# GpSimd's waits in a graph network's gather loops: moved from each group's start into its middle, some of them on another engine's progress

### What is the reference?

```python
h = jnp.maximum(_layernorm(x, axis=-1), 0.0)
x = x + _L1_gnn_ref(h, edge_index, edge_type_8, ...)
#   layer 1, per relation r: h = x @ Wr;  e = leaky_relu(s[src] + d[dst]);  msg = alpha[:, None] * h[src]
h = jnp.maximum(_layernorm(x, axis=-1), 0.0)
x = x + _L2_gnn_ref(h, src, dst, ...)
#   xs = x[start]; e = sigmoid(relu(concat(xs, x[end]) @ We1) @ We2); segment_sum and segment_max of e * xs
h = jnp.maximum(_layernorm(x, axis=-1), 0.0)
x = x + _L3_gnn_ref(h, edge_index, ...)
#   xl[src], xr[dst] in 4 heads of 64; softmax over each dst; out = segment_sum(alpha * xl[src])
```

### What does the change do?

In the gathers of layers 1 to 3 the waits for a group's indices and for its free slot no longer stand ahead of that group, but inside the group before it, ahead of one of its 8 gathers. Layer 2 and 3 ask there, ahead of the third gather, also that VectorE has filled all groups before this one (filled2, filled3 at g * K). Layer 1 asks in its first 38 groups, ahead of the third gather, for 5 * g selected units of VectorE; in later groups, ahead of the sixth, for the store of the group before. Layer 0 gets a wait on the degree count in 17 of its groups. The loops of layers 2 and 3 end four groups earlier, and those four stand unrolled.

```diff
+STEP_IN = 2
-            def gather(n, table, rows, word, h):
+            def gather(n, table, rows, word, h, at, *within):
                 for k in range(K):
+                    if k == at:
+                        ready(*within)
                     pool.indirect_dma_start(...)
...
                     for k in range(K):
+                        if w >= 6 and k == STEP_IN and 0 < g - 6 * GW <= (NG + 5) // 6:
+                            ready((tallied, min(NG + 1, 6 * (g - 6 * GW))))
...
+            def following(g, s, uses):
+                return g + 1, (s + 1) % 4, (uses[0] + (1 if s == 3 else 0),)
+            def free1(g, s, uses):
+                return (ring_in[s], uses[0] * 16 + 16), *(((kept[s], uses[0] * 16),) if late(g, 4) else ())
             def gather1(g, s, uses):
-                ready((ring_in[s], uses[0] * 16 + 16), *(((kept[s], uses[0] * 16),) if late(g, 4) else ()))
-                gather("1a", tab1, g1, M_REL, s)
-            quads(pool, gather1)
+                if isinstance(g, int) and g == 0:
+                    ready(*free1(g, s, uses))
+                last = isinstance(g, int) and g == NG - 1
+                behind = (s - 1) % 4
+                stored = (kept[behind], (uses[0] - (1 if s == 0 else 0)) * 16 + 16)
+                gather("1a", tab1, g1, M_REL, s, 5, *(() if isinstance(g, int) and (g == 0 or last1(g - 1)) else (stored,)),
+                       *(() if last else free1(*following(g, s, uses))))
+            def gather1_by_units(g, s, uses):
+                if isinstance(g, int) and g == 0:
+                    ready(*free1(g, s, uses))
+                gather("1a", tab1, g1, M_REL, s, STEP_IN, (picked1, g * 5), *free1(*following(g, s, uses)))
+            TIED = 38
+            (groups 0 to 37 by gather1_by_units, 38 to 97 by gather1)
...
             def gather2(g, s, uses):
-                ready((ring_in[s], (uses[0] + past("2", s)) * 16 + 16),
-                      *(((summed2, g - 3), (made2, g - 3)) if not isinstance(g, int) or g >= 4 else ()))
-                gather("2", tab2, g2, M_SRC, s)
-            quads(pool, gather2)
+                if isinstance(g, int) and g == 0:
+                    ready(*free2(g, s, uses))
+                last = isinstance(g, int) and g == NG - 1
+                gather("2", tab2, g2, M_SRC, s, STEP_IN, (filled2, g * K), *(() if last else free2(*following(g, s, uses))))
+            quads(pool, gather2, apart=4)
...
+                gather("3a", tab3, g3, M_SRC, s, STEP_IN, (filled3, g * K), *(() if last else free3(*following(g, s, uses))))
+            quads(pool, gather3, apart=4)
```

More of the change, by code:

```diff
@@ L783, in _ @@
             ready((tab_out, 16 * (1 + 1 * NBATCH)))
+            def following(g, s, uses):
+                return g + 1, (s + 1) % 4, (uses[0] + (1 if s == 3 else 0),)
+            def free1(g, s, uses):
+                return (ring_in[s], uses[0] * 16 + 16), *(((kept[s], uses[0] * 16),) if late(g, 4) else ())
             def gather1(g, s, uses):
-                ready((ring_in[s], uses[0] * 16 + 16), *(((kept[s], uses[0] * 16),) if late(g, 4) else ()))
-                gather("1a", tab1, g1, M_REL, s)
-            quads(pool, gather1)
+                if isinstance(g, int) and g == 0:
[10 more added lines that the diff above has]
+            TIED = 38
+            for g in range(6):
+                gather1_by_units(g, g % 4, (g // 4, g // 2))
+            with pool.Fori(0, (TIED - 6) // 4) as i:
+                for u in range(4):
+                    gather1_by_units(i * 4 + (6 + u), (6 + u) % 4, (i + (6 + u) // 4, i * 2 + (6 + u) // 2))
+            with pool.Fori((TIED - 6) // 4, (NG - 10) // 4) as i:
+                for u in range(4):
+                    gather1(i * 4 + (6 + u), (6 + u) % 4, (i + (6 + u) // 4, i * 2 + (6 + u) // 2))
+            for g in range(NG - 4, NG):
+                gather1(g, g % 4, (g // 4, g // 2))
             ready((beta_out, 16), (weights_set, 1))
@@ L801, in _, with free2 @@
             hold(2, rows2, hold2)
+            def free2(g, s, uses):
+                return (ring_in[s], (uses[0] + past("2", s)) * 16 + 16), *(((summed2, g - 3), (made2, g - 3)) if late(g, 4) else ())
             def gather2(g, s, uses):
-                ready((ring_in[s], (uses[0] + past("2", s)) * 16 + 16),
-                      *(((summed2, g - 3), (made2, g - 3)) if not isinstance(g, int) or g >= 4 else ()))
-                gather("2", tab2, g2, M_SRC, s)
-            quads(pool, gather2)
+                if isinstance(g, int) and g == 0:
[3 more added lines that the diff above has]
+            quads(pool, gather2, apart=4)
             whole_segments(2, state2, 2, open_sum[:, 0:2 * D])
@@ L817, in _, with free3 @@
             hold(3, rows3, hold3)
+            def free3(g, s, uses):
+                return (ring_in[s], (uses[0] + past("3a", s)) * 16 + 16), *(((summed3, g - 3), (work3, (g - 4) * STEPS3 + READS3), (kept[s], (uses[0] + groups_at(s) - 1) * 16)) if late(g, 4) else ())
             def gather3(g, s, uses):
[L821 to L824, removed]
+                if isinstance(g, int) and g == 0:
+                    ready(*free3(g, s, uses))
+                last = isinstance(g, int) and g == NG - 1
+                gather("3a", tab3, g3, M_SRC, s, STEP_IN, (filled3, g * K), *(() if last else free3(*following(g, s, uses))))
+            quads(pool, gather3, apart=4)
             pool.wait_ge(weights_set, 2)
```

### What did one profiled run look like?

The page is one execution under the profiler, slowest core; times in us unless marked ns, Lnnn a source line. Parts: engine busy times, 40 slices in busy tenths (PEclk is TensorE's granted clock), DMA queues, the critical chain, the costliest instruction groups (busy, mean ns, idle before and its releaser), DMA issues.

```text
span 5004.6 us, 62563 instructions
## 1 busy us (share of the span) xinstructions
PE 2742.2 (55%) x10678; PEld 1353.1 (27%) x10678; DVE 3878.0 (77%) x10542; ACT 1050.3 (21%) x2428; POOL 3483.6 (70%) x3645
## 2 busy tenths in 40 slices
PE   5854257678950000054444444456777777739992
PEld 3532112237850000031111111132323333313331
DVE  8875999978999866356777777747787788889993
ACT  0000022216850155212222222220000000013331
POOL 6777777737777777777777777747777777715652
PEclk9999977779985555576767666778998988969996
DMA  9420066623222466428888888739999999929980
GB/s 354 156 85 16 1 218 237 233 84 127 52 54 52 132 202 202 119 64 290 284 281 282 287 289 282 271 116 310 307 307 305 308 307 306 304 94 327 332 308 22
DMA packets 458410, 1039.70 MB, mean 208 GB/s; under 512 B 129581, under 2 KB 247829, under 8 KB 428140
## 3 DMA queue, kind: packets, MB, share of 16 engines
q1 hardware_dynamic: 167594, 579.38, 32.3%
q0 software_dynamic: 131968, 217.09, 15.7%
q10 hardware_dynamic: 158658, 241.42, 14.0%
HBM read 559.03 MB, written 476.15 MB: 207 GB/s over the span
## 4 chain that ended last, share of the span: by engine, by line
POOL 40%; issue 20%; PE 16%; DVE 12%; DMA 9%; DVEq 1%; ACT 1%; POOLq 0%; ACTq 0%; SPq 0%
POOL arena L719 24%; POOL weights L761 15%; DMA arena<-tab,ring 7%; PE psum L1377 5%; PE psum L1378 4%; PE psum L1458 4%; DVE arena L2465 1%; DVE arena L1806 1%; DVE arena L2156 1%; DVE arena L2262 1%; DVE arena L2266 1%; DVE arena L2248 1%; DVEq L111 0%; DVE arena L2373 0%; DVE arena L1968 0%
## 5 line engine op out<-in xcount | busy, mean ns | idle before, releaser
L719 POOL DMA_INDIRECT arena<-tab,ring x2352 | 2288.8, 973 | 717.8 <-issue 706.2
L1377 PE MATMUL psum<-arena,ident 128*128 128x512 f32 x1176 | 744.6, 720 | 797.5 <-DMA arena<-tab,ring 609.2
L1806 DVE SCALAR_TENSOR_TENSOR arena<-arena,ns 128x64 f32<-128x64 f32 (+2 forms) x2351 | 869.2, 370 | 304.1 <-ACT arena L973 94.3
L761 POOL DMA_INDIRECT weights<-arena x784 | 766.3, 977 | 263.9 <-issue 238.1
L1378 PE MATMUL psum<-arena,ident 128*128 128x512 f32 x1176 | 688.8, 671 | 0.0
L1377 PEld LDWEIGHTS psum<-arena,ident 128*128 128x128 f32 x1176 | 249.2, 225 | 1186.3 <-issue 984.0
L831 POOL TENSOR_TENSOR arena<-arena,score 128x256 f32<-128x256 f32 x294 | 232.6, 816 | 245.4 <-issue 123.6
L2373 DVE SCALAR_TENSOR_TENSOR arena<-psum,rowb 128x1024 f32<-128x1024 f32 x196 | 239.2, 1220 | 205.0 <-PE psum L1378 204.8
L1458 PE MATMUL psum<-arena,ident 128*128 128x512 f32 x784 | 361.6, 607 | 54.1 <-DVE arena L2465 53.7
L1378 PEld LDWEIGHTS psum<-arena,ident 128*128 128x128 f32 x1176 | 261.4, 222 | 358.2 <-issue 358.2
L1951 DVE SCALAR_TENSOR_TENSOR arena<-iota_row,base,psum 128x200 f32<-128x200 f32 x784 | 277.3, 419 | 20.0 <-DVE arena L1951 8.2
(11 more groups left out here) (430 smaller groups left out, 4414.8 us busy)
## 6 DMA issues: line engine op xcount, KB each, us to landing
put<-zero SPq DMA_DIRECT2D x98, 1040.0 KB
arena<-put SPq DMA_DIRECT2D x98, 1040.0 KB, 7.3
spill<-arena ACTq DMA_DIRECT2D x98, 1024.0 KB, 9.1
arena<-spill SPq DMA_DIRECT2D x98, 1024.0 KB, 8.1
state<-arena ACTq DMA_DIRECT2D x147, 512.0 KB
weights<-zero SPq DMA_DIRECT2D x32, 1600.0 KB, 18.3
arena<-weights SPq DMA_DIRECT2D x32, 1600.0 KB, 9.1
put<-zero SPq DMA_DIRECT2D x14, 3584.0 KB
```

Of the source, the lines that this page charges most:

```text
L719: pool.indirect_dma_start(out=rows[:, h, k, :], out_offset=None, in_=table[:, :], in_offset=bass.IndirectOffsetOnAxis(ap=ring[:, h, word + ...
L761: pool.indirect_dma_start(out=weights0[:, :], out_offset=bass.IndirectOffsetOnAxis(ap=words0[:, g, k:k + 1], axis=0), in_=words0f[:, g, K ...
L1377: pe.matmul(place, lhsT=ident[:, :], rhs=rows_of[0][:, s, columns, 0:width], start=True, stop=False)
L1806: beats.add(dve.scalar_tensor_tensor(out=rows[:, s, k, :], in0=before, scalar=mark(ns, g, k), in1=rows[:, s, k, :], op0=ALU.mult, op1=ALU. ...
```

### What were the times without the change?

| | |
|---|---|
| time, median of 3 runs | 4988.61 us (4983.43 to 4990.66) |
| profiled execution: time, span | 5006.33 us, 5004.6 us |
| GpSimd busy | 3483.6 us (70%), 3645 instructions |
| VectorE busy | 3878.0 us (77%) |
| TensorE busy | 2742.2 us (55%), mean granted clock 0.794 |
| GpSimd gathers of layers 1 to 3 (L719) | 2352, 2288.8 us busy, 973 ns mean |
| GpSimd scatters of layer 0 (L761) | 784, 766.3 us busy, 977 ns mean |

### Did it help?

The edit cost 0.54% of the run time.

The changed kernel took 5014.25 us (median of 8 runs, 5009.13 to 5021.39), the kernel before 4989.13 us on the same chip (8 runs, 4982.63 to 4990.82): a ratio of 1.0054, 95% interval 1.0044 to 1.0065. By the medians the change costs 25.1 us. The ratio isn't the quotient of the two medians, which is 1.0050; in the experiments, too, the two differ by up to 0.0006, some 3 us. TensorE's mean granted clock was 0.799 to 0.804 of 2.4 GHz in the runs of the changed kernel and 0.797 to 0.808 in 28 runs of the kernel before, so the clock is not what cost.

What follows compares the result with a forecast made beforehand. The prediction took GpSimd's issue of gathers to bound all three gather stages. Moved waits removed 0 us and added ones cost 0 to 5 us, so 4988.6 + 0 to 5, taken as 4990 us, 8 times in 10 between 4970 and 5012 us.

Steps and rivals of the forecast that it cites:

- GpSimd paces the gather stages, and its old waits never bite; moving them removes nothing.: Gather stages of layers 1 to 3: GpSimd is the pacemaker, not held by its waits; moving them takes 0 us off.
- Five selected units take 7.5 us where a group takes 10.1 us, so that wait is met: Layer 1: VectorE makes a unit in 1.50 us, five in 7.5 us, against GpSimd's 10.1 us a group; no cost.
- the same for the degree count: Layer 0: the added wait on the degree count was called a similar case to layer 1's met wait on selected units.
- The store of the group before lands in 3.1 us, 4.6 at most, against 6.3 us until the wait: met, narrowly.: Layer 1: the store starts about when its group's last gather lands, and lands within some five gathers before the wait.
- In layers 2 and 3 the fills run ahead; 0 to 5 us for chance stalls.: Layers 2 and 3: VectorE has 26 and 20 per cent slack, its fills stay ahead; 0 to 5 us allowed for stalls.
- The strongest way to a slower end: fills just behind in most groups, 5030 us.: Layers 2 and 3: late fills cost GpSimd some 0.2 us in each of 196 groups; any slower end had chance 0.25.

### Why was the prediction wrong?

The forecast was 4990 us (4970 to 5012); the kernel takes 5014.25 us, 1.0054 of the time before. The sum had put all the added waits at 0 to 5 us; they cost 25.1 us by the medians. The main cause is one wait: from layer 1's group 38 on, GpSimd asks at the sixth gather of a group for the store of the group before. With that wait alone taken out of the changed kernel it took 4996.43 us, 1.0012 of the time before, so that some four fifths of the loss are that wait's; with the wait moved to the store of the group two back it took 4996.07 us.

- **"GpSimd paces the gather stages, and its old waits never bite; moving them removes nothing."** Right. Before, 2314 gaps ahead of gathers were put down to issue at 0.31 us each, and in no stage is the changed kernel faster than the code it replaced: layer 2's gathers take 1000.8 us against 999.4 us, and layer 3's 1011.1 us against 1010.5 us in a kernel that had the old code in that stage.
- **"Five selected units take 7.5 us where a group takes 10.1 us, so that wait is met", and the same for the degree count.** Right. With these waits left in and the store's wait and layers 2 and 3 undone, the kernel took 4992.91 us against 4990.82 us, a ratio of 0.9998 (0.9989 to 1.0007).
- **"The store of the group before lands in 3.1 us, 4.6 at most, against 6.3 us until the wait: met, narrowly."** This is the step that failed. The landing time of a store runs from its issue, and the sum put the time from the group's last gather to that issue at nothing. SyncE can issue the store only when the gathered rows have landed, 2.6 us after the last gather's start where little else moves. While `betas` is written it is 13.4 us: that store of 6272 KB (18.3 us to land) slows the gathers' data, so SyncE's stores come at 1702.21 and then only at 1722.97 us. GpSimd stood 9.12 us there. With the long store made twice the stall was 25.48 us, 16.4 us more, and the second long store was over 16.7 us later than the only one. In the traffic of loads and stores behind it the store's issue came up to 4.1 us behind the last gather and its landing up to 4.2 us behind that, and the wait was overrun in a dozen groups, by 0.2 to 1.1 us. Layer 1's gathers took 997.1 us instead of 984.2 us. Both terms were to be seen before the change: the DMA issues of layer 1 have `betas` at 19.3 us to landing, and SyncE stored at 1703.34 us and then at 1723.76 us. GpSimd didn't notice, as its old wait for a slot stood three groups, some 30 us, behind the last gather into that slot, where the new one stands five gathers, 6.3 us, behind it.
- **"In layers 2 and 3 the fills run ahead; 0 to 5 us for chance stalls."** The term was too small, and the wait that fills most of it was not in the prediction. The fills bite for under 1 us in all, as forecast. But the index load of each stage's second group is asked for at the third gather instead of the ninth, when it isn't there yet: gaps of 5.49 us in layer 2 and 2.10 us in layer 3, each once. With both stages put back as they were the kernel took 5006.6 us, 1.0033 of the time before, so the term measures some 10 us by the ratios (0.0021 of 4990, 6 us to either side), of which the trace shows 8.
- **"The strongest way to a slower end: fills just behind in most groups, 5030 us."** A slower end came, but not by this way: of 63 gaps put down to a fill only a few were longer than the usual 0.3 us.

GpSimd's lost time isn't given back, as layer 1's gathers set its end: layer 2's first gather started 12.5 us later (2269.8 against 2257.3 us).

The Trainium skill, page "DMA: Bandwidth & Descriptors", section "Issuing engines are not separate DMA queues", says that transfers started by ScalarE, SyncE or GpSimd run on the same 16 DMA engines and interleave. The trace agrees: ScalarE's store delayed GpSimd's gathers, and with them SyncE's stores of them, to 1722.97 us, and both moved data in the same 9 us from 1704 us on. But they interleaved unevenly, 4.01 MB in 80 packets for the store beside 0.10 MB in 87 packets for the gathers, and no whole group came through it: between two stores of SyncE 20.8 us passed.

What stays open: the profiled stages account for 14.6 us of the store's wait and the ratios for some 21 us, within the intervals of the runs but not shown. How much of it is the one large stall and how much the dozen small ones is read from one trace (8.8 us and 6.9 us beyond the usual gap); no run parted them. The runs with the long store doubled are one of each kind. That the two queues take turns packet by packet is a reading of two counts; no run changed the size of a packet.

### What carries over to other kernels?

A wait that never bites in one profile has its slack as its safety; moving it from "the slot of four groups ago" to "the store of the group before" turned some 30 us between the last gather and the wait into 6.3 us here, and a burst of another engine's traffic then reached the pacing engine. Add up the whole way from the last gather: its data must land, then the store is issued, then it must land too. Before adding a wait on another queue's progress, look for the longest hole between two of its events, not for the median or the maximum of its landing time. A wait in steady state says nothing of a stage's start: look at the first two groups by themselves.

### What did the runs show that was not expected?

- A single 6.4 MB store from SBUF slowed the small transfers of the gathers to less than half (0.10 MB in 9 us against 0.23 MB), so that the group of gathers within it was complete only after it had landed: its store was issued 20.8 us after the last one, instead of 10 us. With two such stores that gap was 31.8 us with the new wait; without the wait it was 26.5 us. In both kernels a group came through before the second long store had landed.
- In those 9 us both queues got about as many packets through, 80 and 87, of some 50 KB and 1.1 KB each.
- Without the new wait, a ring of four slots swallowed the whole of one long store (no gap over 0.31 us in layer 1's gathers) and all but 6.24 us of two.
